# Edge messages of a graph layer in two tables: the first half summed by source while the second half is still being scattered

## What was changed

The table of messages gets two parts. A bucket holds 1,280 rows in each part instead of 2,432 in all. The groups of bodies 0 to 50 go to part 0, those of bodies 51 to 100 to part 1, and the counts start again at the switch. At the end of body 51 ScalarE waits for all scatters of part 0; from there on it issues the loads of two buckets of part 0 in each body, VectorE makes their one-hots and TensorE sums them in the body after that. The sums stay in SBUF. The stage behind reads part 1 alone, as 10 rows per lane, and VectorE adds the kept sums where ScalarE copied the sums out of PSUM. Clearing covers both parts, 20 rows per lane and bucket. Context lines and a few unchanged ones are cut here.

```diff
--- before.py
+++ after.py
...
 HALF = P // 2
-CAPACITY = 19 * P
+CAPACITY = 10 * P
+PARTS = 2
+PLACES = PARTS * BUCKETS * CAPACITY
+RUN = CAPACITY // P
 MW = D + 1
...
 GROUPS = 2 * HALVES
+CUT = 51
 EPAD = HALVES * HT * P
...
         def _(pool):
-            nc.gpsimd.iota(spare[:, :], [[0, 1]], base=BUCKETS * CAPACITY, channel_multiplier=1,
+            nc.gpsimd.iota(spare[:, :], [[0, 1]], base=PLACES, channel_multiplier=1,
                            allow_small_or_imprecise_dtypes=True).then_inc(spare_set, 1)
...
             sem("e1_window"), sem("e1_stored"), sem("e1_turns"), sem("e1_bases_in"))
-        zero = sb("e1_zero", [P, CAPACITY // P * MW])
+        zero = sb("e1_zero", [P, PARTS * RUN * MW])
         zeroed, cleared = sem("e1_zeroed"), sem("e1_cleared")
-        m_parts = scratch["M"][0:BUCKETS * CAPACITY, :].rearrange("(b p q) d -> b p (q d)", p=P, q=CAPACITY // P)
+        m_parts = scratch["M"][0:PLACES, :].rearrange("(b p q) d -> b p (q d)", p=P, q=PARTS * RUN)
         blk = ctx.enter_context(nc.Block())
...
-def second_by_window(nc, io, scratch, BAD, bucket, slot, lane):
+def second_by_window(nc, io, scratch, BAD, bucket, slot, lane, PART):
...
         below, rest, ones = (sb(f"e2_{n}", [P, P], BF16) for n in ("below", "rest", "ones"))
-        most = sb("e2_most", [1, 1])
+        most, peak = sb("e2_most", [1, PARTS]), sb("e2_peak", [1, 1])
+        MB = sb("e2_mb", [P, 2, 2, RUN, MW])
+        SEL = sb("e2_sel", [P, 2, RUN, HALF])
+        lanes = sb("e2_lanes", [P, HALF])
         pM = [ctx.enter_context(nc.psum_tensor(f"e2_pM{k}", [P, 2, 512], FP32)) for k in range(2)]
         pR = ctx.enter_context(nc.psum_tensor("e2_pR", [P, 2, BUCKETS], FP32))
+        pS = ctx.enter_context(nc.psum_tensor("e2_pS", [P, D], FP32))
         pairs = lambda bank, width: bank[:, :, 0:2 * width].rearrange("p b (t d) -> p b t d", t=2)
...
         most_ready, bad_set = sem("e2_most_ready"), sem("e2_bad_set")
+        lanes_set, sel_ready, s_done, part_ready = sem("e2_lanes_set"), sem("e2_sel"), sem("e2_s_done"), sem("e2_part")
+        m_in = [[sem(f"e2_m_in{k}{b}") for b in range(2)] for k in range(2)]
+        runs = scratch["M"][0:BUCKETS * CAPACITY, :].rearrange("(b p q) d -> b p (q d)", p=P, q=RUN)
         sent = [pool_dma_sem(nc, f"e2_sent{k}") for k in range(RING)]
...
-        def groups(eng, each):
-
-            def body(i):
+        def groups(eng, each, sums=None, load=None):
+            def body(i, part, n=None, k=0):
                 for j in range(4):
                     q = 4 * i + j
-                    earlier = None if isinstance(q, int) and q < 1 else (q - 1, i if j else i - 1, (j - 1) % 4 // 2, (j - 1) % 2)
-                    each((q, i, j // 2, j % 2), earlier)
-
-            iterate(eng, EIT, body)
-            each(None, (GROUPS - 1, EIT - 1, 1, 1))
+                    first = isinstance(i, int) and i in (0, CUT) and j == 0
+                    earlier = None if first and i == 0 else (q - 1, i if j else i - 1, (j - 1) % 4 // 2, (j - 1) % 2, part - first)
+                    each((q, i, j // 2, j % 2, part), earlier)
+                    if sums and n is not None:
+                        sums(n, k, j)
+                if load and part and not (isinstance(i, int) and i == EIT - 1):
+                    load(i - CUT, 0 if n is None else 1 - k)
+            body(0, 0)
+            with eng.Fori(1, CUT) as i:
+                body(i, 0)
+            body(CUT, 1)
+            for k in range(2):
+                body(CUT + 1 + k, 1, k, k)
+            with eng.Fori((CUT + 3) // 2, (EIT - 1) // 2) as m:
+                for k in range(2):
+                    body(2 * m + k, 1, 2 * m + k - CUT - 1, k)
+            body(EIT - 1, 1, EIT - 2 - CUT, 0)
+            each(None, (GROUPS - 1, EIT - 1, 1, 1, 1))
...
                 nc.gpsimd.memset(attr[:, :, :, :], 0.0).then_inc(attr_zeroed, 1)
-                nc.gpsimd.iota(spare[:, :], [[0, 1]], base=BUCKETS * CAPACITY, channel_multiplier=1,
+                nc.gpsimd.iota(spare[:, :], [[0, 1]], base=PLACES, channel_multiplier=1,
                                allow_small_or_imprecise_dtypes=True).then_inc(spare_set, 1)
...
                                allow_small_or_imprecise_dtypes=True).then_inc(bins_set, 1)
-                groups(pool, lambda now, earlier: scatter(*now) if now else None)
+                nc.gpsimd.iota(lanes[:, :], [[1, HALF]], base=0, channel_multiplier=0,
+                               allow_small_or_imprecise_dtypes=True).then_inc(lanes_set, 1)
+                groups(pool, lambda now, earlier: scatter(*now[:4]) if now else None)
                 for j in range(RING):
...
-            fast(act, lambda: groups(act, lambda now, earlier: messages(*now) if now else None))
+            def part(n, k, j):
+                if j == 3:
+                    act.wait_ge(s_done, n + 1)
+                    nc.scalar.activation(PART[:, bass.ds(n, 1), :].rearrange("p o d -> p (o d)"), pS[:, :], ACT.Copy).then_inc(part_ready, 1)
+            def load(n, k):
+                if isinstance(n, int) and n == 0:
+                    for j in range(RING):
+                        act.wait_ge(sent[j], 16 * GT * CUT)
+                for b in range(2):
+                    act.dma_start(MB[:, k, b, :, :].rearrange("p q d -> p (q d)"),
+                                  runs[bass.ds(2 * n + b, 1), :, :].rearrange("o p d -> (o p) d")).then_inc(m_in[k][b], 16)
+            fast(act, lambda: groups(act, lambda now, earlier: messages(*now[:4]) if now else None, part, load))
...
                     pe.wait_ge(bin_ready, q + 1)
-                nc.tensor.matmul(both_tiles, below[:, :], pair(g, half), start=isinstance(q, int) and q + half == 0, stop=True,
+                opening = isinstance(q, int) and q in (0, 4 * CUT) and half == 0
+                if opening and q:
+                    pe.wait_ge(most_ready, 1)
+                nc.tensor.matmul(both_tiles, below[:, :], pair(g, half), start=opening, stop=True,
                                  skip_group_check=True)
...
                 if earlier:
-                    q, _, _, g = earlier
+                    q, _, _, g, _ = earlier
                     totals(q, g, 0)
...
                 if now:
-                    q, i, k, g = now
+                    q, i, k, g, _ = now
                     ranks(q, g, 0)
...
+            def sums(n, k, j):
+                if j < 3:
+                    return
+                pe.wait_ge(sel_ready, 2 * n + 2)
+                wait_from(pe, part_ready, n)
+                for r in range(RUN):
+                    for b in range(2):
+                        last = nc.tensor.matmul(pS[HALF * b:HALF * b + HALF, :], SEL[:, b, r, :], MB[:, k, b, r, 0:D],
+                                                start=(r == 0), stop=(r == RUN - 1), skip_group_check=True)
+                last.then_inc(s_done, 1)
             def run():
                 pe.wait_ge(tri_set, 3)
-                groups(pe, each)
+                groups(pe, each, sums)
...
                                         ALU.is_equal).then_inc(bin_ready, 1)
+            def fullest(part, q):
+                dve.wait_ge(counted, 2 * q)
+                nc.vector.tensor_reduce(most[:, part:part + 1], pR[0:1, 0, :], AX.X, ALU.max).then_inc(most_ready, 1)
+            def selects(n, k, j):
+                if j < 2:
+                    return
+                b = j - 2
+                wait_from(dve, s_done, n)
+                dve.wait_ge(m_in[k][b], 16 * (n // 2 + 1) if isinstance(n, int) else 8 * (n - k) + 16)
+                nc.vector.tensor_tensor(SEL[:, b, :, :], MB[:, k, b, :, D:MW].to_broadcast([P, RUN, HALF]),
+                                        lanes[:, :].unsqueeze(1).to_broadcast([P, RUN, HALF]), ALU.is_equal).then_inc(sel_ready, 1)
...
-            def places(q, i, k, g):
+            def places(q, i, k, g, part):
...
                 dve.wait_ge(chain, 3 * q + 1)
-                nc.vector.tensor_tensor(place[:, :], rank[:, :], slot[:, bass.ds(GT * q, GT)], ALU.add).then_inc(chain, 1)
+                nc.vector.scalar_tensor_tensor(place[:, :], rank[:, :], float(BUCKETS * CAPACITY * part), slot[:, bass.ds(GT * q, GT)], ALU.add,
+                                               ALU.add).then_inc(chain, 1)
                 dve.wait_ge(chain, 3 * q + 2)
...
                 if now:
-                    bins_of(*now)
+                    bins_of(*now[:4])
                 if earlier:
...
                 if now:
-                    onehots(*now)
+                    onehots(*now[:4])
                 if earlier:
...
                     places(*earlier)
+                if now and isinstance(now[0], int) and now[0] == 4 * CUT:
+                    fullest(0, now[0])
...
                 dve.wait_ge(bins_set, 1)
-                groups(dve, each)
-
-                dve.wait_ge(counted, 2 * GROUPS)
```

(41 more changed lines are left out.)

## What the kernel has to compute

```python
edge_index = jnp.stack([src, dst])
h = jnp.maximum(_layernorm(x, axis=-1), 0.0)
x = x + _L1_gnn_ref(h, edge_index, edge_attr_4, ...)
...
row, col = (edge_index[0], edge_index[1])        # src, dst
e0 = edge_attr_tensor[:, 3:4]; e1 = edge_attr_tensor[:, :3][:, None, :]
xj0, xj1 = _split(node_features[col])
m0, m1 = _tp(xj0, xj1, e0, e1, wm000, wm011, wm101, wm110)
d0, d1 = _lin(xj0, xj1, lm0, lm1)
msgs = _merge(m0 + d0, m1 + d1)
agg = jax.ops.segment_sum(msgs, row, num_segments=N)
a0, a1 = _split(agg)
u0, u1 = _tp(x0, x1, a0, a1, wu000, wu011, wu101, wu110)
```

## Baseline

| what | value |
|---|---|
| time, median of 3 runs (lowest to highest) | 5981.98 us (5972.2 to 5982.05) |
| the profiled execution: time, span | 5981.25 us, 5979.1 us |
| busy share of the span: PE, VectorE, ScalarE, GpSimd | 68%, 63%, 13%, 60% |
| second edge stage | to about 4775 us |
| sums by source | about 4775 to 5160 us |
| DMA over the span | 1220.13 MB, 204 GB/s |

### Its profile

How to read it: one execution, slowest core, us unless ns; L and a number is a source line. 1 busy time by engine, 2 the same in 40 slices (tenths; PEclk the granted TensorE clock), 3 DMA queues, 4 the chain that set the end, 5 groups by cost and what they waited for, 6 DMA issues and landing times. The chain is left out here.

```text
span 5979.1 us, 107336 instructions
## 1 busy us (share of the span) xinstructions
PE 4055.1 (68%) x30886; PEld 2473.2 (41%) x30886; DVE 3760.4 (63%) x10102; ACT 775.3 (13%) x2216; POOL 3597.1 (60%) x3384
## 2 busy tenths in 40 slices
PE   7388877777788776974444445544445377698998
PEld 4144444444444444743333344433334377432322
DVE  6367777677767765545555555555555433389998
ACT  1011111111111112421111111111111100000000
POOL 0377777777777773017777777777777600164443
PEclk9999999999999997557778777778777799899999
DMA  4356555655555555345555565555555499898986
GB/s 169 108 178 189 179 179 179 190 180 179 187 183 181 182 186 158 123 144 181 181 179 179 181 182 179 176 178 181 180 178 179 154 424 422 319 313 298 302 295 232
DMA packets 517439, 1220.13 MB, mean 204 GB/s; under 512 B 111576, under 2 KB 299946, under 8 KB 491548
## 3 DMA queue, kind: packets, MB, share of 16 engines
q1 hardware_dynamic: 296164, 895.13, 43.9%
q0 software_dynamic: 158672, 282.68, 16.2%
q10 hardware_dynamic: 62514, 41.13, 2.3%
HBM read 841.85 MB, written 376.76 MB: 204 GB/s over the span
## 5 line engine op out<-in xcount | busy, mean ns | idle before, releaser
L1091 POOL DMA_INDIRECT m_table<-e_ms,e_rows x1616 | 1609.9, 996 | 511.8 <-issue 449.4
L523 POOL DMA_INDIRECT e_g<-h_table,e_src x1616 | 1580.0, 978 | 497.6 <-issue 476.1
L99 DVE TENSOR_TENSOR e_pr<-e_pW,e_g 128x128 f32<-128x128 f32 (+1 forms) x4848 | 1042.8, 292 | 592.6 <-DMA e_g<-h_table,e_src 464.5
L1137 PE MATMUL e_pR<-e_bin,e_rest 128*128 128x200 bf16 x808 | 241.9, 299 | 1066.3 <-DVE e_hit L1182 1064.5
L602 PE MATMUL e_pW<-e_fc,e_hid 128*128 128x448 f32 x1616 | 754.0, 594 | 0.0
L1147 PE MATMUL e_pM<-e_yw,e_oh 128*128 128x160 f32 x3232 | 675.6, 364 | 11.9 <-DVE e_oh L1189 11.9
L1505 POOL TENSOR_TENSOR u_z<-u_rep,u_a 128x1344 f32<-128x1344 f32 x112 | 380.8, 3400 | 400.3 <-PE u_pU L1602 283.6
L1137 PEld LDWEIGHTS e_pR<-e_bin,e_rest 128*128 128x128 bf16 x808 | 83.5, 103 | 1240.9 <-DVE e_hit L1182 1238.3
L1147 PEld LDWEIGHTS e_pM<-e_yw,e_oh 128*128 128x128 f32 x3232 | 584.1, 237 | 14.8 <-issue 12.2
L615 PE MATMUL e_pS<-e_pr,e_st 128*32 128x160 f32 x12928 | 538.1, 306 | 14.4 <-DVE e_pr L99 13.9
L615 PEld LDWEIGHTS e_pS<-e_pr,e_st 128*32 128x32 f32 x12928 | 379.5, 111 | 335.3 <-issue 239.1
(11 more groups left out here) (182 smaller groups left out, 5157.0 us busy)
## 6 DMA issues: line engine op xcount, KB each, us to landing
m_table<-e_zero SPq DMA_DIRECT2D x100, 1529.5 KB
n_mb<-m_table SPq DMA_DIRECT2D x98, 1529.5 KB
e_rel<-rel_row SPq DMA_DIRECT2D x202, 512.0 KB
e_attr<-in_attr_row SPq DMA_DIRECT2D x202, 500.0 KB
u_rep<-x_table SPq DMA_DIRECT2D x112, 672.0 KB
u_rep<-a_table SPq DMA_DIRECT2D x112, 672.0 KB
e_es<-in_es SPq DMA_DIRECT2D x202, 256.0 KB
u_rep<-x_table SPq DMA_DIRECT2D x112, 448.0 KB
```

What stands on the lines that cost most here:

```text
L99: mult = lambda o, a, b: nc.vector.tensor_tensor(o, a, b, ALU.mult)
L523: nc.gpsimd.indirect_dma_start(G[:, 2 * k + g, t, :], None, scratch["H0"], bass.IndirectOffsetOnAxis(ap=src[:, k, tile:tile + 1], axis=0)) ...
L1091: nc.gpsimd.indirect_dma_start(scratch["M"], bass.IndirectOffsetOnAxis(ap=rows[:, j, t:t + 1], axis=0), MS[:, j, t, :], None).then_inc(sen ...
L1137: nc.tensor.matmul(both_tiles, rest[:, :], pair(g, half), start=False, stop=True, skip_group_check=True)
```

## Measured

New time over old: 1.0109, so slower.

The changed kernel took 6049.22 us (median of 4 runs, 6030.03 to 6053.89), the kernel before 5982.01 us beside it: a ratio of 1.0109, with a 95% interval of 1.0083 to 1.0134. It is slower by 67 us, where 159 us less were forecast. The profiled execution took 6030.03 us, its span is 6027.7 us.

A forecast was written before the change was run, and what follows sets the result against it. The prediction took GpSimd's scatters to bound the edge stage and loads the stage behind. From 5982 us it took 179 off and added 20 (15 and 5) for 5823 us, range 5785 to 5885.

The forecast's parts named there:

- What bounds the stage: Second edge stage: GpSimd sets the pace, 769 scatters in 1000 us, so four groups (16 scatters) take 20.8 us.
- VectorE's 326 us for scatters: Edge stage before: VectorE waits 326 us for scatters to land, so the chain ranking and placing messages runs ahead of GpSimd.
- the charge of 15 us: Second half of the edge stage: 15 us added for late loads and stalls in the chain.
- The counter-case that the prediction named: Loop from a sum over next load to its one-hots outlasts GpSimd by 4.5 us, costing 220 us: 6023 us; slower 0.07.
- The work added to VectorE and TensorE: Bodies 52 to 100: two 0.75 us one-hots, 3.2 to 3.9 us of sums per body, fitting VectorE's 6.8 us wait.
- The mean DMA share: Second half of the edge stage: by the bytes, the DMA share goes from 0.58 to about 0.77.
- The shorter stage behind: Load-bound stage summing by source: 10 rows per lane and bucket instead of 19, 377 us to 198 us, 179 us less.
- The other charge: 5 us added for a longer clearing of the table and the switch of counts.

## Review

### Why the prediction was wrong

The main cause of the slowdown: in the second half of the edge stage the added loads of the table's first part make the edge rows (the tiles `e_rel` and `e_attr`, loaded by SyncE) land about 15 us after their issue in place of 10. Since the edge rows have only two buffers, the loop of load, one-hot, messages and next load sets the pace, at 26.0 us a body (four groups of 512 edges) instead of the 20.8 us of GpSimd's scatters. The edge stage grew by 238 us; the shorter stage behind, which sums by source, gives back 161. With four buffers for the edge rows and node rows, and with the same loads and sums, the changed kernel took 5821 us, 0.976 of the kernel before, instead of 1.011.

- What bounds the stage: right for the kernel before, GpSimd with 20.8 us a body, but a second loop lay just under it. From the one-hot that waited to the issue of `e_attr` for the next body took 9.8 us in one body of the trace after (10.7 in the mean of 34), and the landing took 9.8 us in one body of the trace before (10.1 in the mean of 27): together 19.6 to 20.8 us, so the margin was about 1 us at most. This is an estimate put together from two traces, since in the trace before the first of these terms (10.5 us) also holds VectorE's waits for scatters. The sign was in the trace before: the edge one-hots waited 22.4 us in 29 small pieces, released by "issue", which there stood for a landing that the profile doesn't record. I read only the largest wait, VectorE's 326 us for scatters, as the slack of the whole chain.
- The step that failed is the charge of 15 us for "late loads and stalls in the chain": it assumed that GpSimd keeps the pace in the second half. The edge stage grew by 238 us. A body takes 26.0 us, 5.2 us above GpSimd's pace, and 48 times 5.2 us are 250 us, close to that growth; the landing of the edge rows alone grew by 5.1 us, from 10.1 to 15.2 us.
- The counter-case that the prediction named, a loop that outlasts GpSimd's pace, had the price about right (4.5 us a body, 220 us, 6023 us in all against 6049 measured) and the loop wrong, so that its number came close was luck. It was the loop through the added loads themselves. These had landed when they were needed: the one-hots of the first part had 0.0 us of idle time ahead of them in the changed kernel, although the median load took 11.7 us. The loads hurt another transfer, not their own user.
- The work added to VectorE and TensorE: right that it fits. The one-hots took 0.82 us each where 0.75 was forecast, and with the sums alone (loads removed, one run) the kernel took 5828 us, against 5965 us for the kernel before beside it, with 21.2 us a body. Yet the sums do matter in one way: ScalarE waits for them before it issues the next loads, and that put the issue 0.5 us behind the edge rows. With the issue moved ahead of that wait the kernel took 5895 us (0.992 of the kernel before beside it) and a body 22.8 us, the same as with the loads alone. So of the 5.2 us a body, about 2 come from the loads as such and about 3 from the moment of their issue.
- The mean DMA share was right as a sum of bytes (0.77 forecast at full pace, 0.80 with four buffers) and misled: the changed kernel showed 0.66 and still lost to its loads, since within the bodies read the DMA engines are full for some 12 us and then stand half idle or more while the groups are worked off. Putting the two loads of a body into its two halves changed nothing (6040 us, ratio 1.013, 25.7 us a body): that they fall into the same burst is read from the DMA share in 2 us steps, and not tried otherwise.
- The shorter stage behind: 161 us measured for 179 forecast. The stage behind is still bound by its loads, at a DMA share of 0.96, but moves 380 GB/s where it moved 409; a lane's run in one load is now 6.4 KB in place of 12.2 KB, which I take for the reason without having tried it. The other charge, 5 us for a longer clearing of the table and the switch of counts: the clearing cost next to nothing, its issues run to 2296 us, before to 2294 us; the switch was not read by itself.

The Trainium skill, "Perfetto Trace Analysis", section "Optimization Strategy", says that the same gap repeated on the engine that should be saturated can mean that the next tile finds no room, by the number of buffers or the size of the tiles; this case agrees as to the number, with GpSimd's gaps of up to 5.8 us in the changed kernel gone, 0.3 us at most, with four buffers. The Trainium skill, "DMA: Bandwidth & Descriptors", section "Queues, rings and completion order", says that a DMA engine takes turns between the queues that have work for it. By that a load on ScalarE's queue takes service from edge rows on SyncE's queue whether it is issued just before or just after them; the landings of 12 and 15 us agree that it takes some in both orders, and no run here shows the turns themselves.

### What to carry to other kernels

Before moving transfers under a stage that "has room", take every prefetch loop of that stage and add up issue, landing and the use up to the next issue; what counts is its margin under the engine that sets the pace, not the mean DMA share. Small waits put down to "issue" on an instruction that reads a loaded tile were here the sign that such a loop was nearly full. More buffers were worth more here than moving the added loads about: they took the changed kernel from 1.011 to 0.976 of the time before, an earlier issue of the loads to 0.992, and splitting the loads gave nothing (1.013).

### What the runs showed of the hardware

The same bytes landed at very different times depending on some 3 us of order: edge rows in 11.9 us (mean) when the 1.6 MB of the first part, which ScalarE issues, went out 3 us ahead of them, in 15.1 us when it went out 0.5 us behind, and in about 10 us without it. And DMA engines at a mean share of 0.66 were at 0.9 to 1.05 for 12 us on end in the body read, so here the mean share said little about landing times.
